# Node stage of a graph layer with routed experts: parts of 3, 6 and 8 tiles instead of 7, another order of choice and sums, rows normalised on ScalarE

## The diff under test

The 49 tiles are split into parts of 3, 6, 8, 8, 8, 8 and 8. VectorE runs `add_up(0)`, `add_up(1)`, the two offsets, and then `choose(n)`, `offset(n + 1)`, `add_up(n + 2)`. An offset is minus the mean times the reciprocal deviation; ScalarE makes each normalised row from it as scale times row plus offset, ahead of its copies for the same part. GpSimd issues two powers before the first scatters instead of three. TensorE ranks a part directly behind its gates. All else is the same with sizes by part.

```diff
-PART = 7
-PARTS = NN // PART
+SIZES = (3, 6, 8, 8, 8, 8, 8)
+FIRST = (0, 3, 9, 17, 25, 33, 41, 49)
+PART = max(SIZES)
+PARTS = len(SIZES)
...
             def load(n):
                 if n >= 2:
-                    sp.wait_ge(normed, PART * (n - 1))
+                    sp.wait_ge(normed, FIRST[n - 1])
                     sp.wait_ge(x1_out[n % 2], 16 * (n // 2))
...
-            for n in range(min(3, PARTS)):
-                root(n)
+            root(0)
+            root(1)
             for n in range(PARTS):
                 pool.wait_ge(slots_ready, n + 1)
-                for k in range(PART):
-                    t = n * PART + k
+                for k in range(SIZES[n]):
+                    t = FIRST[n] + k
...
-                if n + 3 < PARTS:
-                    root(n + 3)
+                if n + 2 < PARTS:
+                    root(n + 2)
...
+            def normalise(n):
+                act.wait_ge(offset_ready, n + 1)
+                for k in range(SIZES[n]):
+                    nc.scalar.activation(acc[:, FIRST[n] + k, 0:D], y[:, n % 2, k, :], ACT.Identity,
+                                         bias=offsets[:, n % 2, k:k + 1], scale=rstd[:, n % 2, k:k + 1]
+                                         ).then_inc(normed, 1)
...
-            for n in range(PARTS + 1):
-                if n < PARTS:
-                    copy_nT(n)
-                if n >= 1:
-                    exponent(n - 1)
+            for n in range(PARTS):
+                normalise(n)
+                copy_nT(n)
+                exponent(n)
...
-            for n in range(PARTS + 1):
-                if n < PARTS:
-                    for m in range(first_pair(n), first_pair(n + 1) + 1):
...
-                if n >= 1:
-                    rank(n - 1)
+            for n in range(PARTS):
+                for m in range(first_pair(n), first_pair(n + 1) + 1):
...
+                rank(n)
...
-            def normalise(n):
+            def offset(n):
+                w = SIZES[n]
                 dve.wait_ge(rstd_ready, n + 1)
-                for k in range(PART):
-                    V.tensor_scalar(acc[:, n * PART + k, 0:D], y[:, n % 2, k, :], mean[:, n % 2, k:k + 1],
-                                    rstd[:, n % 2, k:k + 1], ALU.subtract, ALU.mult).then_inc(normed, 1)
+                V.scalar_tensor_tensor(out=offsets[:, n % 2, 0:w], in0=mean[:, n % 2, 0:w], scalar=-1.0,
+                                       in1=rstd[:, n % 2, 0:w], op0=ALU.mult, op1=ALU.mult).then_inc(offset_ready, 1)
...
-            for n in range(PARTS + 2):
-                if n < PARTS:
-                    add_up(n)
-                if 1 <= n <= PARTS:
-                    normalise(n - 1)
-                if n >= 2:
-                    choose(n - 2)
+            add_up(0)
+            add_up(1)
+            offset(0)
+            offset(1)
+            for n in range(PARTS - 1):
+                choose(n)
+                if n >= 1:
+                    offset(n + 1)
+                if n + 2 < PARTS:
+                    add_up(n + 2)
+            choose(PARTS - 1)
```

More of the change, by code:

```diff
@@ L1529 @@
 assert N + P <= NP
-PART = 7
-PARTS = NN // PART
+SIZES = (3, 6, 8, 8, 8, 8, 8)
+FIRST = (0, 3, 9, 17, 25, 33, 41, 49)
+PART = max(SIZES)
+PARTS = len(SIZES)
 CAP = NT * P
 NO_TILE = EXPERTS * CAP
-assert PARTS * PART == NN
+assert FIRST == tuple(sum(SIZES[:n]) for n in range(PARTS + 1)) and FIRST[-1] == NN
 def finish_and_route(nc, c, acc, ytab, out, gate_w, gate_b, w1t, w1, w1_in, w2t, w2, w2_in, xs, expert_row, row_of_tile):
@@ L1552, in finish_and_route @@
         eps_var, mean, rstd = sb("eps_var7", [P, 2, PART]), sb("mean7", [P, 2, PART]), sb("rstd7", [P, 2, PART])
+        offsets, offset_ready = sb("offsets", [P, 2, PART]), sem("offset_ready")
         nT = sb("nT", [P, 2, 2 * D])
@@ L1590, in finish_and_route @@
         total_ps = c.ps[4][:, 0:EXPERTS]
-        tiles = lambda n: slice(n * PART, (n + 1) * PART)
+        tiles = lambda n: slice(FIRST[n], FIRST[n + 1])
         by_head = acc[:, 0:NN, 0:HX].rearrange("p t (h d) -> p t h d", h=HEADS)
-        table = lambda ap, n: ap[n * PART * P:(n + 1) * PART * P, :].rearrange("(t p) d -> p t d", p=P)
+        table = lambda ap, n: ap[FIRST[n] * P:FIRST[n + 1] * P, :].rearrange("(t p) d -> p t d", p=P)
         by_expert = lambda ap: ap.rearrange("p (t e) -> p t e", e=EXPERTS)
-        pairs = [(n, i) for n in range(PARTS) for i in range(0, PART, 2)]
-        first_pair = lambda n: n * (len(pairs) // PARTS)
+        pairs = [(n, i) for n in range(PARTS) for i in range(0, SIZES[n], 2)]
+        first_pair = lambda n: sum(1 for m, _ in pairs if m < n)
         @block.sync
@@ L1601, in load @@
                 if n >= 2:
-                    sp.wait_ge(normed, PART * (n - 1))
+                    sp.wait_ge(normed, FIRST[n - 1])
                     sp.wait_ge(x1_out[n % 2], 16 * (n // 2))
-                sp.dma_start(y[:, n % 2, :, :], table(ytab, n)).then_inc(y_in[n % 2], 16)
+                sp.dma_start(y[:, n % 2, 0:SIZES[n], :], table(ytab, n)).then_inc(y_in[n % 2], 16)
             load(0)
@@ L1613, in _ @@
                 sp.wait_ge(x1_ready, n + 1)
-                sp.dma_start(table(out, n), y[:, n % 2, :, :]).then_inc(x1_out[n % 2], 16)
+                sp.dma_start(table(out, n), y[:, n % 2, 0:SIZES[n], :]).then_inc(x1_out[n % 2], 16)
                 if n + 2 < PARTS:
@@ L1649, in root @@
                 if n >= 2:
-                    pool.wait_ge(normed, PART * (n - 1))
-                G.tensor_tensor(rstd[:, n % 2, :], eps_var[:, n % 2, :], c.minus_half[:].broadcast_to([P, PART]), ALU.pow
+                    pool.wait_ge(normed, FIRST[n - 1])
+                w = SIZES[n]
+                G.tensor_tensor(rstd[:, n % 2, 0:w], eps_var[:, n % 2, 0:w], c.minus_half[:].broadcast_to([P, w]), ALU.pow
                                 ).then_inc(rstd_ready, 1)
-            for n in range(min(3, PARTS)):
-                root(n)
+            root(0)
+            root(1)
             for n in range(PARTS):
                 pool.wait_ge(slots_ready, n + 1)
-                for k in range(PART):
-                    t = n * PART + k
+                for k in range(SIZES[n]):
+                    t = FIRST[n] + k
                     rows = P if t < LAST else LAST_ROWS
@@ L1669, in _ @@
         def _(act):
+            def normalise(n):
[4 more added lines that the diff above has]
+                                         ).then_inc(normed, 1)
             def copy_nT(n):
                 for m in range(first_pair(n), first_pair(n + 1)):
-                    width = min(2, PART - pairs[m][1]) * D
+                    width = min(2, SIZES[n] - pairs[m][1]) * D
                     act.wait_ge(turned, m + 1)
@@ L1679, in exponent @@
                 act.wait_ge(gap_ready, n + 1)
-                nc.scalar.activation(gap[:], gap[:], ACT.Exp).then_inc(exp_ready, 1)
-            for n in range(PARTS + 1):
-                if n < PARTS:
-                    copy_nT(n)
-                if n >= 1:
-                    exponent(n - 1)
+                nc.scalar.activation(gap[:, 0:SIZES[n]], gap[:, 0:SIZES[n]], ACT.Exp).then_inc(exp_ready, 1)
+            for n in range(PARTS):
+                normalise(n)
+                copy_nT(n)
+                exponent(n)
         @block.tensor
@@ L1696, in turn @@
                     pe.wait_ge(nT_ready, m - 3)
-                for k in range(first, min(first + 2, PART)):
-                    t = n * PART + k
+                for k in range(first, min(first + 2, SIZES[n])):
+                    t = FIRST[n] + k
                     pe.wait_ge(normed, t + 1)
@@ L1720, in rank @@
                     pe.wait_ge(slots_ready, n - 1)
-                mine = both16[:, n % 2, :]
-                out_ps = place_ps[n % 2]
+                w = SIZES[n]
+                mine = both16[:, n % 2, 0:w * EXPERTS]
+                out_ps = place_ps[n % 2][:, 0:w * EXPERTS]
                 nc.tensor.matmul(out_ps, before16[:], mine, start=True, stop=False, skip_group_check=True)
-                for k in range(1, PART):
-                    nc.tensor.matmul(out_ps[:, k * EXPERTS:], ones16[:], mine[:, 0:(PART - k) * EXPERTS],
+                for k in range(1, w):
+                    nc.tensor.matmul(out_ps[:, k * EXPERTS:], ones16[:], mine[:, 0:(w - k) * EXPERTS],
                                      start=False, stop=False, skip_group_check=True)
                 nc.tensor.matmul(by_expert(out_ps), ones16[:],
-                                 so_far16[:, n % 2, :].unsqueeze(1).broadcast_to([P, PART, EXPERTS]),
+                                 so_far16[:, n % 2, :].unsqueeze(1).broadcast_to([P, w, EXPERTS]),
                                  start=False, stop=True, skip_group_check=True).then_inc(ranked, 1)
-            for n in range(PARTS + 1):
-                if n < PARTS:
-                    for m in range(first_pair(n), first_pair(n + 1) + 1):
[L1734 to L1737, removed]
```

(76 more changed lines are left out.)

## The program it belongs to

```python
def reference(x, src, dst, edge_attr_3, ...):       # x: 6250 x 256, 100,000 edges
    xn = _layernorm(x)
    x = x + _L0_gnn_ref(xn, ...) + _L0_mix_ref(xn[None], ...)[0]    # edge attention, linear attention
    return x + _L0_ffn_ref(_layernorm(x)[None], ...)[0]

def _L0_ffn_ref(x, Wg, bg, W1, b1, W2, b2):          # 8 experts, hidden 1024, the best 2 of each row
    gate_scores = jnp.einsum('bsd,ed->bse', x, Wg) + bg
    topk_scores, topk_idx = jax.lax.top_k(gate_scores, 2)
    topk_probs = jax.nn.softmax(topk_scores, axis=-1)
    combine = jnp.sum(topk_probs[..., None] * jax.nn.one_hot(topk_idx, 8), axis=-2)
    for e in range(8):
        h = jax.nn.relu(jnp.einsum('bsd,hd->bsh', x, W1[e]) + b1[e])
        out = out + combine[..., e:e + 1] * (jnp.einsum('bsh,dh->bsd', h, W2[e]) + b2[e])
    return out
```

## Baseline

| what | value |
|---|---|
| time, median of 3 runs | 2861.79 us |
| the profiled execution's own time, and its span | 2860.37 us, 2858.6 us |
| granted TensorE clock, mean over the span | 0.915 |
| node stage, first instruction of VectorE to the experts' first DMA issue | 1795.6 to 1994.3 us |
| first and last scatter issued by GpSimd (L1662) | 1840.0 us, 1976.7 us |
| granted clock, 1840 to 1996 us; 2060 to 2858 us | 0.50; 0.99 |
| copy of 128x256 by ScalarE (L1979), mean of one | 372 ns |

### Profiler output for the unedited kernel

How to read it: one execution, slowest core, us unless ns; L and a number is a source line. 1 busy time by engine, 2 the same in 40 slices (tenths; PEclk the granted TensorE clock), 3 DMA queues, 4 the chain that set the end, 5 groups by cost and what they waited for, 6 DMA issues and landing times. The chain is left out here.

```text
span 2858.6 us, 49848 instructions
## 1 busy us (share of the span) xinstructions
PE 2310.0 (81%) x10496; PEld 1676.6 (59%) x10497; DVE 1891.0 (66%) x4172; ACT 1140.1 (40%) x2610; POOL 1157.5 (40%) x1086
## 2 busy tenths in 40 slices
PE   2888667887787888626999999440999999999997
PEld 1555445655555655415777777440677777777775
DVE  6445578997887988798999998672333333333333
ACT  5445356775667766623443434110111111111111
POOL 3067577777777777302111210285111111111111
PEclk9989889999998999958999999555999999999999
DMA  6779678998988988406999998593122222222221
GB/s 165 252 233 313 232 248 289 298 302 280 292 285 274 299 285 294 136 0 213 297 295 292 296 293 254 191 316 136 28 34 34 34 34 34 34 34 34 34 34 23
DMA packets 301579, 532.18 MB, mean 186 GB/s; under 512 B 48063, under 2 KB 183036, under 8 KB 288684
## 3 DMA queue, kind: packets, MB, share of 16 engines
q1 hardware_dynamic: 227596, 287.51, 32.6%
q0 software_dynamic: 58736, 135.68, 18.4%
q10 hardware_dynamic: 15152, 108.04, 10.0%
HBM read 346.81 MB, written 184.23 MB: 186 GB/s over the span
## 5 line engine op out<-in xcount | busy, mean ns | idle before, releaser
L544 POOL DMA_INDIRECT msg<-htab,big x784 | 751.9, 959 | 339.6 <-issue 236.1
L1030 PE MATMUL banks<-big,onehotT 128*128 x1760 | 507.2, 413 | 49.1 <-DVE eprod L1160 45.3
L1913 POOL DMA_INDIRECT out<-big,node x105 | 163.2, 1554 | 707.0 <-DVE big L2018 699.8
L1478 PE MATMUL banks<-msg,onehot 128*128 128x264 f32 x1760 | 421.4, 393 | 21.4 <-DVE msg L1433 13.5
L1030 PEld LDWEIGHTS banks<-big,onehotT 128*128 128x128 f32 x1760 | 317.8, 201 | 120.4 <-issue 80.4
L1966 PE MATMUL banks<-w,big 128*128 x1680 | 381.5, 380 | 2.4 <-DVE big L2009 2.4
L1160 DVE TENSOR_TENSOR eprod<-banks,enc 128x528 f32<-128x528 f32 x440 | 305.9, 705 | 114.8 <-PE banks L1030 69.1
L1478 PEld LDWEIGHTS banks<-msg,onehot 128*128 128x128 f32 x1760 | 326.6, 190 | 91.4 <-issue 37.4
L1944 PE MATMUL banks<-big 128*128 x840 | 379.2, 594 | 0.4 <-issue 0.2
L1966 PEld LDWEIGHTS banks<-w,big 128*128 128x128 f32 x1680 | 320.3, 191 | 90.8 <-issue 52.4
L1079 ACT ACTIVATE enc<-banks 128x512 f32<-128x512 f32 x440 | 258.7, 592 | 126.5 <-DVE eprod L1160 108.1
(11 more groups left out here) (325 smaller groups left out, 2883.7 us busy)
## 6 DMA issues: line engine op xcount, KB each, us to landing
msg<-mtab SPq DMA_DIRECT2D x440, 264.0 KB, 3.5
mtab<-msg ACTq DMA_DIRECT2D x98, 1056.0 KB, 5.6
dl_all<-dlrows SPq DMA_DIRECT2D x110, 256.0 KB, 4.9
big<-xs SPq DMA_DIRECT2D x105, 132.5 KB, 2.1
msg<-htab,big POOLq DMA_INDIRECT x784, 4.2
big<-in_w1t SPq DMA_DIRECT2D x8, 1024.0 KB, 10.9
w<-in_w2t SPq DMA_DIRECT2D x8, 1024.0 KB, 12.7
att_cols<-attr_parts SPq DMA_DIRECT2D x330, 24.0 KB
```

The lines of the kernel that those rows point to most:

```text
L544: nc.gpsimd.indirect_dma_start(msg[:, slot, k, :], None, htab, bass.IndirectOffsetOnAxis(ap=src[:, t:t + 1], axis=0)).then_inc(gathered, 16)
L1030: last = nc.tensor.matmul(hdst_ps[b][:, e, :], onehotT[:, s % 2, 2 * k + e, :], hrows[:, bass.ds(blk[k], 1), :].rearrange("p o n -> p (o n)"),
L1478: last = nc.tensor.matmul(bank(mine[k]), onehot[:, s, 2 * k + e, :], msg[:, s, 2 * k + e, :], start=False, stop=(e == 1), skip_group_check ...
```

## Forecast, written ahead of the run

GpSimd's unpaused stream of 98 scatters and its powers was taken to bound the node stage; a first scatter 19 us earlier, less 8 us given back, leaves 11 us: 2851 us, between 2844 and 2861.

## Timing with the edit

About level: a run takes 0.26% less time than it did.

The kernel with the change takes 2856.91 us (median of 22 runs) beside 2864.02 us of the kernel before on the same chips: a ratio of 0.9974, 95% interval 0.9968 to 0.998, or 0.26% less. The profiled execution took 2855.05 us, with a span of 2853.2 us and a mean granted clock of 0.918.

The account below looks back on a forecast made before the run.

Parts of the forecast that it names:

- What bounds the stage: Node stage: GpSimd issues 98 scatters and four powers without a pause, 137.8 us together; only an earlier first scatter shortens it.
- The first scatter: Head of the node stage: small parts of 3 and 6 tiles start it at 1821 instead of 1840.0, 19 us earlier.
- The dry time of GpSimd: Before the slots of parts 1 and 2: GpSimd has no scatter for some 6 us, then another 1 to 2.
- The steady parts: From part 3 on: 16 scatters and a power last 22 to 23 us and cover the chain of 19 to 20.
- The way to a slower kernel: Offset, rows, gates, choice take 26 us a part, not 19.5; GpSimd dry in five parts; 2871 us; slower given 0.09.
- 19 less 8 leaves 11 us: Whole node stage: 19 us from the earlier first scatter, less 8 us given back, leaves 11 us, giving 2851 us.
- the powers outside it: GpSimd's stream: four powers of 8.4 us in all before; five after, one of them falling in the dry time.
- the issue time: GpSimd's stream: issuing the 98 scatters costs 28.8 us beside their 100.6 us busy.
- ScalarE's rows: Part 2's chain to its slots: eight rows on the scalar engine take 3.3 us.

Follow-up runs that it names:

- all eight kernels: The kernel before, the kernel after (0.9974), and six variants of them, each run beside the kernel before; the variants' ratios run from 0.9949 to 1.0052.
- The one-input passes: Kernel after the change, with VectorE's two passes of sums in parts 2 to 6 replaced by passes with one tensor input, head sums left out; ratio 0.9949.

## Looking back

### Why the time fell by 7 us and not by 11

Main cause of the gain: GpSimd's stream of 98 scatters sets the end of the node stage, and its first scatter now starts 24.3 us after the stage's start instead of 44.4. The stage became 8.6 us shorter, and the time fell by 0.26% (0.20 to 0.32%), some 7.4 us. Main cause of the shortfall from 11: the same 98 scatters took 8.2 us longer, because VectorE's passes of sums beside them held more of them, for longer.

- **What bounds the stage** (the prediction: GpSimd issues the scatters without a pause and waits for no other engine, so only an earlier first one helps, unless it runs dry). Right in what sets the end: in all eight kernels the end of the last scatter and the experts' first DMA issue lie 15.9 to 16.2 us apart. Wrong in that GpSimd waited for no other engine: VectorE's passes of sums lengthened its instructions, by 7.3 us already before the change.
- **The first scatter** (forecast 19 us earlier). It came 20.1 us earlier. This needs small first parts and the earlier choice together, the first one behind two parts of sums instead of three: either alone brought it 7.4 to 7.5 us forward. With the order and ScalarE's rows, but seven parts of 7 tiles, the stage was 2.1 us shorter than before; with the sizes alone it was 8.9 us longer, since GpSimd waited 13.1 us for the slots of parts 1 and 2. Together they made it 8.6 us shorter.
- **The dry time of GpSimd** (forecast: between its small first part and part 1 about 6 us without a scatter, ahead of part 2 another 1 to 2 us). It was 5.2 us (a wait of 3.5 and a power of 1.7) and 0.3 us. Right in kind, some 2 us too much.
- **The steady parts** (forecast: offset, rows, gates and choice take 19 to 20 us in series, less than GpSimd's 22 to 23). The chain took 19.5 us. GpSimd took 24.5, so the chain never set the pace there. The way to a slower kernel named in the prediction, a chain of 26 us, did not come.
- **The step that failed: "19 less 8 leaves 11 us".** The sum took the 98 scatters at the 100.6 us that they had before and had no term for a hold by VectorE. They took 108.8 us, 8.2 us more. The profile before had them at 1026 ns in the mean, and 0.96 us for most, and the powers at 2111 ns in the mean where an undisturbed one takes 1.51 us; the differences were there to be asked about. They come from VectorE's two passes of sums a part: of the ten scatters that start beside one, all ten end only 0.83 to 0.85 us behind it. Before, eight passes of 2.02 us ran beside the stream and held six scatters for 4.9 us and two powers for 2.4 us; after, it is ten passes, each of 2.29 us, and all ten hold a scatter, for 12.5 us. With each pass cut into one short instruction a tile, nothing else changed, the scatters took 98.4 us, the stage ended 4.6 us earlier and the ratio to the kernel before was 0.995 (0.9934 to 0.9967). With passes of 1.42 and 1.35 us in place of 2.29 (a kernel that left the head sums out of five parts) the scatters took 103.0 us.
- **How much of the fit was luck.** Four smaller misses leaned the other way: the first scatter was 1.1 us earlier than forecast, the dry time some 2 us shorter, the powers outside it 1.7 us shorter, as none was held, and the issue time 0.8 us shorter. Without them the longer scatters would have left under 3 of the 11 us instead of 8.6. The forecast of 2851 us also stood on three runs of the kernel before, with a median of 2861.79 us; the median of 22 was 2864.02.
- **ScalarE's rows** (the prediction priced eight of them at 3.3 us; they took 4.0). With the rows back on VectorE the last scatter ended 0.2 us earlier and the ratio was the same, 0.9974: this part of the change is worth nothing by itself.

On what holds the scatters, the Trainium skill (SBUF — State Buffer, section "Who interferes with whom") says that VectorE and GpSimd share a pair of ports to SBUF as an exclusive lock: a VectorE instruction with two SBUF inputs, against a GpSimd instruction that reads SBUF, or one in a 2-port mode, competes for it, and whichever of the two starts first keeps it for its whole length while the other blocks. The traces agree in what they can show: the end of the scatter is tied to the end of the pass, and short passes let it through. The same section reports a probe in which `tensor_tensor` did not stall a DMA issued by GpSimd; for the indirect DMAs measured here that does not hold, as all ten that started beside one were held. The one-input passes that held a scatter as well ran 2048 elements in 1.35 us where the two-input pass took 2.29, which fits the second kind that the page names. That it is a port, and which, no run here shows.

The hold on GpSimd grew by 5.2 us, from 7.3 to 12.5. With parts of 7 in the new order it was 10.0 us. So about 2.7 us came with the new order, which puts a fifth part of sums beside the stream (2.1 us a part with passes of 2.02 us), and about 2.5 us with the larger parts, whose passes are 0.27 us longer each. What stays open is by what means a pass holds a scatter.

### What to carry to other kernels

When a stage is a stream of GpSimd-issued DMAs, move its first one forward only together with what feeds the second and third part, since a small first part runs out quickly. Then look at the mean of one DMA against its smallest: what lay between them here was mostly another engine's long instruction, and it grew when work was moved beside the stream. Cutting VectorE's long passes into short ones costs a little VectorE time (0.5 us a pass here) and gives GpSimd its turn.

### What the runs showed of the hardware that was not expected

- A scatter issued by GpSimd takes 0.96 us by itself and 2.0 to 2.5 us when it meets a VectorE pass of 2.29 us over 2048 elements with two inputs. All ten that start beside BATCH_NORM_STATS2 after the change take 0.96 us; beside VectorE's rows, one-input instructions of 256 columns, they take 0.96 to 1.17 us (before, and with the rows back on VectorE).
- GpSimd's power of seven columns, 1.51 us by itself, is held in the same way: 2.83 and 2.58 us beside VectorE's passes of 2.02 us before the change.
- Eight two-input instructions of 256 columns in a row (2.77 us) lengthen a scatter beside them by 0.2 us at most, though each lasts 0.42 us in the mean and they follow each other at a pitch of about 0.34 us, without a gap: a scatter of 1.11 us starts and ends while the row of eight is running.
- An activation of 256 columns from SBUF to SBUF with scale and bias from SBUF takes 588 ns, and eight in a row 4.04 us, a pitch of 0.49 us; VectorE makes the same row at a pitch of 0.32 us (seven in 2.35 us before). The Trainium skill (ScalarE: Activation LUTs, section "What ACT_TABLE_LOAD costs") gives 186 ns and 0.833 ns a column, about 93 ns more for each such operand and an overlap of about 93 ns; by that estimate, worked out for two operands, it is 585 and 492 ns, and the trace agrees.
